# Graph attention on eight cores: edges in sixteen transfers, six half buffers, and a mask ring of five

**Profile.** The page is one execution under the profiler, slowest core; times in us unless marked ns, Lnnn a source line. Parts: engine busy times, 40 slices in busy tenths (PEclk is TensorE's granted clock), DMA queues, the critical chain, the costliest instruction groups (busy, mean ns, idle before and its releaser), DMA issues.

```text
span 241.0 us, 10416 instructions; the slowest of 8 cores (232.6 to 241.0 us)
## 1 busy us (share of the span) xinstructions
PE 188.3 (78%) x4574; PEld 179.2 (74%) x4574; DVE 213.0 (88%) x236; ACT 204.6 (85%) x349; POOL 194.7 (81%) x292
## 2 busy tenths in 40 slices
PE   5999877885749666798497676995999299999920
PEld 5599546774749666798497676995999299999920
DVE  1489889999999999999999994999999378999875
ACT  2289979999999999999999999999999999912040
POOL 3439999999999999999993999089999999992000
PEclk9988877999997995999979977999799779999985
DMA  6999999820297099203970990059408900001001
GB/s 98 264 319 235 74 79 82 78 27 3 22 88 69 3 83 73 29 3 30 86 68 3 87 86 10 4 46 91 46 5 65 105 12 3 5 3 49 3 4 44
DMA packets 4413, 14.95 MB, mean 62 GB/s; under 512 B 400, under 2 KB 1808, under 8 KB 3472
## 3 DMA queue, kind: packets, MB, share of 16 engines
q0 software_dynamic: 2064, 8.39, 41.3%
q1 hardware_dynamic: 2304, 5.90, 9.0%
HBM read 38.93 MB, written 0.52 MB: 164 GB/s over the span
## 4 chain that ended last, share of the span: by engine, by line
PE 39%; DVE 28%; issue 25%; POOL 4%; DMA 2%; SPq 0%; DVEq 0%; ACT 0%
PE psum L936 30%; DVE shared L647 10%; DVE G L725 5%; DVE G L720 4%; PE psum L870 4%; PE psum L854 3%; POOL kept L428 3%; DMA own_xT_sb<-own_xT 2%; DVE kept L639 2%; PE psum L845 2%; DVE x_part L663 1%; DVE kept L614 1%; DVE psum L712 1%; POOL wide_F L381 1%; DVE sum_F L737 1%
## 5 line engine op out<-in xcount | busy, mean ns | idle before, releaser
L505 ACT ACTIVATE kept<-s_rows,d_steep 128x512 uint8<-128x512 f32 x263 | 162.6, 724 | 0.0
L374 POOL TENSOR_SCALAR kept<-s_rows,d_steep 128x512 uint8<-128x512 f32 x185 | 124.5, 686 | 0.1
L936 PE MATMUL psum<-G,kept 128*128 128x66 f16 x2048 | 74.5, 199 | 17.6 <-issue 11.4
L936 PEld LDWEIGHTS psum<-G,kept 128*128 128x128 fp8e4 x2048 | 70.7, 101 | 18.8 <-issue 18.8
L936 PE MATMUL psum<-F,shared 128*128 128x66 f16 x2048 | 73.2, 198 | 9.3 <-issue 9.3
L639 DVE TENSOR_TENSOR kept<-psum,kept 128x2048 int32<-128x2048 int32 (+1 forms) x33 | 73.2, 2217 | 6.3 <-PE psum L870 6.3
L936 PEld LDWEIGHTS psum<-F,shared 128*128 128x128 fp8e4 x2048 | 70.5, 101 | 9.9 <-issue 9.8
L647 DVE TENSOR_TENSOR shared<-kept,psum 128x2048 int32<-128x2048 int32 (+1 forms) x33 | 73.2, 2219 | 0.6
L870 PE MATMUL psum<-identb,edge 128*128 128x128 bf16 x256 | 22.2, 236 | 10.3 <-DVE shared L647 6.1
L870 PEld LDWEIGHTS psum<-identb,edge 128*128 128x128 bf16 x256 | 16.8, 106 | 12.2 <-issue 6.3
L428 POOL TENSOR_SCALAR kept<-s_rows,d_steep 128x512 uint8<-128x512 f32 x30 | 20.2, 687 | 6.7 <-DVE s_rows L601 6.6
(11 more groups left out here) (96 smaller groups left out, 92.6 us busy)
## 6 DMA issues: line engine op xcount, KB each, us to landing
edge<-adj POOLq DMA_DIRECT2D x7, 1024.0 KB, 17.2
shared<-xT SPq DMA_DIRECT2D x7, 512.0 KB, 11.9
edge<-adj POOLq DMA_DIRECT2D x2, 512.0 KB, 19.9
shared<-xT SPq DMA_DIRECT2D x2, 256.0 KB, 5.5
own_xT_sb<-own_xT SPq DMA_DIRECT2D x2, 256.0 KB, 10.2
y<-own_x SPq DMA_DIRECT2D x1, 512.0 KB, 18.9
out<-y SPq DMA_DIRECT2D x1, 256.0 KB, 2.0
out<-y SPq DMA_DIRECT2D x2, 128.0 KB, 1.9
```

What stands on the lines that cost most here:

```text
L374: last = nc.gpsimd.tensor_scalar(to, s, 1.0, dd, ALU.mult, ALU.add)
L505: last = nc.scalar.activation(to, s, ACT.Relu, bias=dd)
L936: last = nc.tensor.matmul(acc[n][:, col:col + BC], masks[:, h, u, b * P:(b + 1) * P, e], values[:, q * QB + u * E + e, h].rearrange("p s c ...
```

**Old kernel.**

| | before |
|---|---|
| median of 3 runs, us | 244.3 |
| profiled execution, us / span of its slowest core, us | 243.14 / 241.0 |
| spans of the 8 cores, us | 232.6 to 241.0 |
| mean granted TensorE clock of the 8 cores | 0.895 to 0.949 of full speed |
| busy, us: PE / DVE / ACT / POOL | 188.3 / 213.0 / 204.6 / 194.7 |
| chain that ended last, shares of the span | PE 39%, DVE 28%, issue 25%, POOL 4% (L428, the leading tiles, 3%) |
| queue of the edges (q0): packets, MB, share of 16 engines' span | 2064, 8.39, 41.3% |
| edge transfers of 1,024 KB / of 512 KB, median us from issue to landing | 17.2 (7) / 19.9 (2) |

**Task.**

```python
def layer(h, adj, W, a):                       # 8192 nodes, 128 inputs, 4 heads of 32
    Wh = (h @ W.T).reshape(n, 4, 32).transpose(1, 0, 2)
    score_src = einsum('knd,kd->kn', Wh, a[:, :32])[:, :, None]
    score_dst = einsum('knd,kd->kn', Wh, a[:, 32:])[:, None, :]
    e = leaky_relu(score_src + score_dst, 0.2)
    alpha = softmax(where(adj == 0, -inf, e), axis=-1)      # adj: 8192 x 8192 int32
    return (alpha @ Wh per head).reshape(n, 128)
out = layernorm(x + layer(x, adj, W, a))
```

**Modification.**

`CQ` goes from 4 steps to 2, `NC` from 2 buffers to 6, so `edge` holds 12 steps and not 8; `NS` goes from 6 to 5. The first six transfers are all issued at the start, the other ten at the steps of the new `LOAD_AT`. The edges lie in HBM with the row block ahead of the partition. ScalarE gets 8 tiles and not 9 in every fourth step of the second group, and GpSimd one more.

```diff
--- before.py
+++ after.py
@@ -8,7 +8,7 @@
 U, E = 2, 2
 IB = 4
 QB = U * E
-CQ = 4
+CQ = 2
 
 
 def gat_layernorm(nc, xT, own_xT, own_x, adj, params, HEADS, D_OUT, out):
@@ -32,7 +32,7 @@
     STEPS = GROUPS * QUADS
     CHUNK = CQ * QB * P
     CHUNKS = STEPS // CQ
-    NC, NS, NL, NT = 2, 6, 4, 2
+    NC, NS, NL, NT = 6, 5, 4, 2
     WORDS = QB * ROWS // 4
     HC = D_OUT + 1
     BC = 2 * HC
@@ -48,7 +48,7 @@
     PRE = 3
     LEAD = 4
     LAST_WEIGHED = QUADS - 1
-    LOAD_AT = {2: 6, 3: 9, 4: 13, 5: 16, 6: 20, 7: 24}
+    LOAD_AT = {6: 7, 7: 9, 8: 11, 9: 13, 10: 14, 11: 16, 12: 18, 13: 20, 14: 22, 15: 24}
     PITCH = 256
     X_CUTS = (0, 1) + tuple(range(2, QUADS + 1, 2))
     XCH = len(X_CUTS) - 1
@@ -71,7 +71,7 @@
 
         if k < len(FIRST_TILES):
             return FIRST_TILES[k]
-        return 10 if k < QUADS else 9
+        return 10 if k < QUADS else 9 - (k % 4 == 0)
 
     def dve_tiles(k):
 
@@ -189,7 +189,6 @@
         y_loaded = sem("y_loaded")
         x_loaded = [sem(f"x_loaded{n}") for n in range(XCH)]
         edge_loaded = [sem(f"edge_loaded{n}") for n in range(NC)]
-        first_loaded = sem("first_loaded")
         a_set = sem("a_set")
         wa_psum = sem("wa_psum")
         wa_copied = sem("wa_copied")
@@ -356,7 +355,7 @@
 
                 if c >= NC:
                     pool.wait_ge(transposed, (c - NC + 1) * CQ)
-                nc.gpsimd.dma_start(edge[:, c % NC], adj[c]).then_inc(edge_loaded[c % NC], 16)
+                nc.gpsimd.dma_start(edge[:, c % NC], adj[c].rearrange("b p e -> p b e")).then_inc(edge_loaded[c % NC], 16)
 
             def compare(k, some):
                 if not some:
@@ -433,10 +432,7 @@
             lead(POOL_FIRST)
             pool.wait_ge(x_loaded[X_CUTS.index(QUADS // 2)], 16)
 
-            half = CHUNK // 2
-            nc.gpsimd.dma_start(edge[:, 0, :, 0:half], adj[0, :, :, 0:half]).then_inc(first_loaded, 16)
-            nc.gpsimd.dma_start(edge[:, 0, :, half:], adj[0, :, :, half:]).then_inc(edge_loaded[0], 16)
-            for c in range(1, NC):
+            for c in range(NC):
                 load_edges(c)
             lead(POOL_EARLY - POOL_FIRST)
 
@@ -857,9 +853,7 @@
 
             def transpose_edges(k):
                 c = k // CQ
-                if k == 0:
-                    pe.wait_ge(first_loaded, 16)
-                elif k % CQ == 0 or k == CQ // 2:
+                if k % CQ == 0:
                     pe.wait_ge(edge_loaded[c % NC], 16 * (c // NC + 1))
 
                 if k >= NT:
@@ -974,7 +968,7 @@
     xT = given("xT", [d_in, nodes], fp32)
     own_xT = given("own_xT", [d_in, own], fp32)
     own_x = given("own_x", [P, own // P, d_in], fp32)
-    adj = given("adj", [groups * quads // CQ, P, IB, CQ * QB * P], i32)
+    adj = given("adj", [groups * quads // CQ, IB, P, CQ * QB * P], i32)
     params = given("params", [P, d_in + 2 + heads * d_out], fp32)
     out = nc.dram_tensor("out", [P, own // P, d_in], fp32, kind="ExternalOutput").ap()
     gat_layernorm(nc, xT, own_xT, own_x, adj, params, heads, d_out, out)
@@ -1001,8 +995,8 @@
     maps = []
     for c in range(CORES):
         rows = slice(c * own, (c + 1) * own)
-        edges = adj[rows].reshape(groups, IB, P, quads // CQ, CQ * QB * P).transpose(0, 3, 2, 1, 4)
+        edges = adj[rows].reshape(groups, IB, P, quads // CQ, CQ * QB * P).transpose(0, 3, 1, 2, 4)
         maps.append({"xT": xT, "own_xT": flat(x[rows].T), "own_x": flat(x[rows].reshape(own // P, P, d_in).transpose(1, 0, 2)),
-                     "adj": flat(edges).reshape(groups * quads // CQ, P, IB, CQ * QB * P), "params": params})
+                     "adj": flat(edges).reshape(groups * quads // CQ, IB, P, CQ * QB * P), "params": params})
     r = run_bass_kernel_spmd(nc, maps, core_ids=list(range(CORES)))
     return np.concatenate([r.results[c]["out"].transpose(1, 0, 2).reshape(own, d_in) for c in range(CORES)], axis=0)
```

**Forecast.** VectorE was taken to set the pace, idling only when TensorE's transposed mask is late. From 244.3 us, 6.5 us of saved waits less 2.3 us of later start gave 240.0 us, between 234.5 and 245.5 us.

**Outcome.** New time over old: 1.0113, so slower.

The changed kernel takes 246.25 us (median of 4 runs, 245.36 to 247.56); the kernel before, 243.93 us beside it. The ratio is 1.0113, with a 95% interval of 1.0062 to 1.0164: a loss of about 1.1%, and the forecast was a gain of 1.8% (240.0 from 244.3). Ratios and their intervals are taken over fast runs alone, which leaves out an execution over 1.5% above the fastest of the same kernel, while medians are over all runs. The profiled execution took 245.36 us; its slowest core, core 1, has a span of 243.5 us against 241.0.

The account below looks back on a forecast made before the run.

Parts of the forecast that it names:

- 6.5 us of saved waits: VectorE's waits for TensorE: 5 us saved on transposes and about 1.5 us from shorter stops during the first group's sums.
- 2.3 us of a later start: Start of GpSimd: six half-size issues at 0.76 us cost 4.6 us, 2.3 us more, ahead of the leading tiles.
- The mechanism of the stops: TensorE mid-block: its own instructions arrive late behind edge transfers; longest stop 4.3 us, giving 5.1 us of idle VectorE.
- no single burst should hold TensorE's instructions as long: Edge transfers in the loop: halved and issued at least four steps ahead, each should delay TensorE's instructions for less time.
- 5 us of the 6.3 us as saved: VectorE's waits for transposes, 6.3 us in all before the change: 5 us of them should go.
- another 1.5: First group's sums: shorter TensorE stops should save about 1.5 us more.
- The strongest contrary case: Stops depend on bytes in flight and merely move; later start and shorter ring are paid in full: 247 us.
- its price of an issue: GpSimd at the start: each half-size transfer costs 0.76 us to issue, six cost 4.6 us.
- The ring of five: Ring of masks cut to five: should hold nobody up, since ScalarE runs about four steps ahead of VectorE.
- the half buffers: GpSimd's two waits for a half buffer, 11.1 us, should go, but this frees slack only.

**Why the prediction was wrong.**

The forecast was 240.0 us, from 244.3 less 6.5 us of saved waits plus 2.3 us of a later start. Measured were 246.25 us, outside its range of 234.5 to 245.5 and on the other side of the kernel before.

**The main cause.** TensorE's instructions went on arriving late behind edge transfers, so the saving did not come, and the later start was paid. VectorE's waits for TensorE on the slowest core went from 10.1 to 11.0 us, where 6.5 us less had been forecast, and the rest of the span grew by 2.0 us on average over the cores. On the slowest core that is 0.9 and 1.6 us, the 2.5 us between the two spans (241.0 and 243.5 us). The lower granted clock of the changed kernel (0.820 to 0.840, against 0.895 to 0.949 in the profile of the kernel before) is not the cause: the kernel before took a median of 243.3 us in 19 later executions, at 0.80 to 0.84.

**The mechanism of the stops was read rightly.** The prediction took TensorE's halts in mid-block for its own instructions arriving late behind edge transfers. They come with the same count of matmuls left on every core, and on the slowest core the six long ones between 125 and 190 us each end 1.3 to 1.5 us after a 16 KB packet of the instruction queue has landed. Without the ten later transfers these packets land 2.9 to 5.3 us ahead of the same matmuls and the stops all but vanish: 233.66 us, 12.6 us less, and no wait of VectorE for TensorE between 60 and 205 us.

**The step that failed: "no single burst should hold TensorE's instructions as long", and so "5 us of the 6.3 us as saved".** Single bursts still held them as long: the longest stop fell from 4.3 to 3.4 us on the slowest core, but over the eight cores it was 4.5 us before and 4.3 after. VectorE's waits for transposes on the slowest core went from 6.3 to 7.0 us where 5 were to be saved, and its waits at the first group's sums, where another 1.5 were to be saved, from 3.8 to 4.0. A block of instructions comes late when its packet has to start while a transfer is in flight, and the loop now has ten transfers of 10.0 to 11.9 us where it had six of 15.1 to 17.5: 108 us in flight and not 99. The strongest contrary case named in the prediction, that the stops go with what is in flight and merely move, comes closest to what happened (it was put at 247 us); but the bytes of the loop fell from 6 to 5 MB and the waits did not fall with them, and its ring cost nothing.

One part stays unexplained here: TensorE's stops did shrink in sum, from 23.5 to 16.0 us on the slowest core, and VectorE's waits did not. A step of TensorE took 4.86 us where its granted clock was 0.81 (without the ten later transfers) and 4.30 us at full clock (in the changed kernel), against two passes of 2.2 us of VectorE, so at 0.81 it has nothing to make up a stop with; that this is why the stops come through is argued, not shown. With only the ring of the kernel before changed, at 0.82, 21.0 us of stops made 9.7 us of waits.

**A term that was left out: what the new order of the edges in HBM does to the transfers.** With the row block ahead of the partition, a partition's part of a transfer is four runs of 4 KB and not one of 16 KB. The diff shows it, and the prediction gave it no term in the loop; only its price of an issue contains it. With the old order put back and all else changed, the kernel took 242.8 us, 3.4 us less; that is still 2.8 us above the forecast. The short runs cost twice: an issue took 0.81 us instead of 0.60, which put the first step 1.1 us later, and the queue's share of the engines rose from 44.6% to 49.0%, with VectorE's waits at 11.0 instead of 8.8 us. So the halving and the earlier issue gain at most a little (0.7% below the kernel before by the ratio, interval 0.989 to 0.9974, and 0.2% by the medians), and the new order turned this into a loss.

**The start was sized rightly.** Forecast were 4.6 us for six issues and 2.3 us of delay; measured were 4.73 us, and the first mask at 37.6 us instead of 35.2. The price of 0.76 us fits because it was read from a half transfer of the kernel before, whose partitions also have four runs of 4 KB; with the old order the six cost 3.46 us. That such a delay is paid nearly in full was shown where nothing stops TensorE: 1.41 us of added GpSimd work made the kernel 1.33 us longer. Three issues instead of six brought the start back but won nothing (246.31 us): the three later transfers fell into TensorE's work, and VectorE waited 13.3 us on the slowest core.

**The ring of five and the half buffers were judged rightly.** The ring alone left the kernel before at 243.39 us beside 243.32. In the changed kernel ScalarE waited 8.7 us for it, but VectorE did not wait for ScalarE between 60 and 205 us. GpSimd's 11.1 us of waiting for half buffers went away; on the slowest core VectorE waited for GpSimd neither before nor after in that stretch, so nothing shows a gain from it. It was not changed by itself, and neither were the four tiles that went from ScalarE to GpSimd.

**What stays open.** Whether the 2.2 us of waits between the two HBM orders come from the packets' number or from the time they hold the queues was not separated, and the spread between the cores (233.8 to 243.5 us in one execution) was traced to their waits, not to why some cores stop more than others. The cores go in pairs: with three of the first six transfers moved into the loop, the spans of cores 0/1, 2/3, 4/5 and 6/7 were 232.3/241.2, 233.1/242.1, 233.5/244.3 and 232.7/243.2 us. The run without later transfers took them from all cores at once, so it does not say how much of a core's stops comes from its own transfers and how much from those of the other core of its pair.

**What to carry to other kernels.**

When an engine halts in the middle of a block for nothing that the profile names, and all cores halt at the same instruction, look for instructions late behind data transfers: the packets of the instruction queue show whether one lands just before each stop ends. Halving the transfers is no remedy by itself. Here the time with a transfer in flight grew from 99 to 108 us and the waits with it; with the old HBM order it was 104 us and the waits fell a little, so that time alone does not foretell them. Before cutting a transfer, work out the length of its contiguous runs in HBM: issue time and the queue's share follow them, and a layout that merely permutes the input can cost more than the cutting gains. Where the pacing engine has no slack, work ahead of its first step is paid: 1.33 us for 1.41 us here. Moving transfers into idle stretches of the engine that stops would be the next thing to try; no run here did.

**What the runs showed of the hardware.**

Late instructions were a large cost: taking ten transfers out of the loop was worth 12.6 us of 246, and single stops lasted up to 4.5 us, as long as a whole step of TensorE (4.30 us at full clock). The Trainium skill, in "DMA: Bandwidth & Descriptors", section "Queues, rings and completion order", says that a DMA engine takes turns between its queues a whole packet at a time; no run here shows the turns themselves. What the traces show is that an instruction packet took 0.9 to 1.8 us with edge transfers in the loop and 0.9 to 1.3 us without (slowest core of either, 125 to 200 us), and that the last one landed 1.3 to 1.5 us and 2.9 to 5.3 us ahead of the same six matmuls.

A 512 KB transfer that casts int32 to int8 took 10.8 us from issue to landing with 16 KB runs and 11.2 us with 4 KB runs (medians of sixteen), and its issue 0.60 and 0.81 us.

The eight cores are not alike in time and go in pairs: with edge transfers in the loop, the spans of two paired cores differ by 5.2 to 6.0 us on average over 76 executions, and those of any other two by 3.1 to 4.4 us; without these transfers all eight lie within 1.9 us.

TensorE's granted clock differs between executions of one and the same kernel: the kernel before had 0.895 to 0.949 over the cores in its profiled execution (243.14 us) and 0.818 to 0.836 in a later one (242.86 us). A block of 64 matmuls of the changed kernel took 2.34 us at 0.81 against 2.09 us at full clock. Where VectorE sets the pace, that clock cost nothing that can be measured.
